# Routes of the second and the last layer inside the attentions of their layers, and other orders on the way into the slots

## The chip, the cores and the metric

The kernel runs on one core of one Trainium2 chip, in one launch. The metric is the device time of that launch in microseconds, as the median of some runs. A core has five engines with a queue of instructions each: TensorE (PE; its weight loads are listed as PEld), VectorE (DVE), ScalarE (ACT), GpSimd (POOL) and SyncE (SP), which only issues DMAs. They wait for each other through semaphores. SBUF is the working memory of 128 partitions, PSUM ("banks") has eight banks, into which TensorE writes.

## The reference, cut to what matters

Four layers stand one after the other; each has an attention (or what takes its place) and an FFN on the same normalised input, and their product is added to the stream. There are 8 x 256 = 2048 tokens of width 128.

```python
x = L0_attn_x                                   # (8, 256, 128)
for each of the four layers:
    xn = _layernorm(x, axis=-1)
    s = attention(xn)
    g = _silu(ffn(xn))
    x = x + s * g

def _L1_attn_ref(...):                          # second layer: squared scores
    q = _apply_rope(_rmsnorm(q, norm_w), cos, sin)
    k = _apply_rope(_rmsnorm(k, norm_w), cos, sin)
    scores = jnp.einsum('bqhd,bkhd->bhqk', q, k)
    pattern = jnp.square(scores / D_HEAD) * causal
    z = jnp.einsum('bhqk,bkhd->bqhd', pattern, v).reshape(B, S, D_MODEL)
    return x + z @ Wo.T * SCALE

def _L1_ffn_ref(...):                           # second layer: two of eight experts
    gate_scores = jax.nn.softmax(jnp.einsum('btc,ce->bte', x, Wg) + bg, axis=-1)
    topk_scores, topk_idx = jax.lax.top_k(gate_scores, TOP_K)
    top_probs = jax.nn.softmax(topk_scores, axis=-1)
    ...

def _L2_ffn_ref(...):                           # third layer: soft slots, 64 experts x 32 slots
    logits = (jnp.einsum('tzd,ed->tze', x, phi_w) + phi_b).reshape(t, z, n, p)
    D = jax.nn.softmax(logits, axis=3)          # dispatch: over the slots of an expert
    C = jax.nn.softmax(logits, axis=2)          # combine: over the experts of a slot
    X_tilde = jnp.einsum('tznp,tzd->npd', D, x)
    ...
    Y = jnp.einsum('tznp,npH->tzH', C, Y_tilde)

def _L3_attn_ref(...):                          # last layer: batch norm over all tokens, then softmax
    xa = jnp.einsum('btc,dc->btd', x, Wm_attn)
    xa = (xa - mean) * jax.lax.rsqrt(var + EPS) * bn_gamma + bn_beta
    ...

def _L3_ffn_ref(...):                           # last layer: one of seven experts, and one shared
    routed = jax.nn.softmax(s_raw_MN[:, :Nr].astype(jnp.float32), axis=-1)
    _, idx_MK = lax.top_k(routed, K - KS)
    ...
```

## The kernel before

Everything is float32. The stream and the normalised tokens `xn` lie in SBUF with the width on the partitions and the 2048 tokens along the row. A stage is a block of code with one program for each engine; all engines meet at its end, and the next stage starts when the last of them is there. `build` lists the stages. Inside a stage each engine runs its instructions in the order in which its program is written, and nothing else sets the order.

A **route** is a stage (`route`, L865) with a tail of small VectorE steps. TensorE makes the logits of 16 blocks of 128 tokens (L911) and transposes the tokens into four banks (L916), ScalarE takes the exponential and stores the turned tokens, VectorE finds the best experts of each token, TensorE counts them (L921, L922), and VectorE works out each token's place in the list of its expert (`count_before`, `to_tiles`). Each VectorE step waits for the one before it (`then`, L963). `send_row` (L491) then has GpSimd write a block's rows to their places in DRAM by indirect DMA, 32 in the second layer and 16 in the last; layer 1 here is the second layer (they are counted from 0), layer 3 the last. In the route of layer 1 GpSimd also clears `big_b` (L952) and copies the turned tokens (L957).

`squared_attention` (L1594) follows the route of layer 1. Its first part is a loop over eight **items** (q and k of four chunks of 512 tokens): TensorE projects (L1676) and turns (L1668), ScalarE squares and scales, GpSimd multiplies by the cosines (L1860), VectorE by the sines (L1813) and adds (L1816); after items 4 and 8 VectorE inverts the mean squares (`invert`). Its second part is a loop over 32 **units** (a sequence and a quarter of the heads): TensorE makes scores (L1701, L1704), ScalarE squares them (L1779), VectorE masks them (L1833), TensorE multiplies by the values (L1716). The scores take turns in six PSUM banks: `take_bank` hands out the next one and `wait_free` has TensorE wait until its last user is done. GpSimd sends the rows when its items are over.

`slots_in` is the way into the slots of layer 2, in 16 blocks of 128 tokens. For a block VectorE takes maxima over an expert's slots (L2648) and over a slot's experts (L2654), subtracts the first for the dispatch weights (L2658) and sums them (L2667); GpSimd subtracts the second for the combine weights (L2692), scales the dispatch weights (L2698) and adds the two halves of the combine weights (L2703), which VectorE then sums (L2678). ScalarE stores the logits of the next block but one from four banks (L2593), takes the exponential for the combine weights (L2601), stores their transposes (L2609) and takes the exponential of the next block's dispatch weights (L2597). TensorE makes logits, transposes and the sums into the slots (L2551).

`batchnorm_attention` follows the route of layer 3: it adds low-rank products to the weights (L2870), projects into twelve tiles (L2878), which ScalarE copies and VectorE takes statistics of (L2908); GpSimd meanwhile sends the rows. Then come `causal_softmax`, `shared_expert` (a stage in which GpSimd has nothing to do) and the experts that read the sent rows.

## Time and profile before

| | us |
|---|---|
| median of 3 runs | 1551.79 (1550.33 to 1552.62) |
| the profiled execution's own time | 1551.08 |
| its span, from the first to the last instruction | 1549.3 |
| route of layer 1 | 377.8 to 405.3 |
| squared attention: items / units | 405.8 to 437 / 437 to 522.8 |
| way into the slots, its 15 full blocks | 1027.6 to 1235.5 |
| route of layer 3 | 1349.4 to 1371.6 |
| batch norm | 1372.1 to 1395.0 |
| causal softmax | 1395.9 to 1430.9 |
| shared expert | 1431.2 to 1455.4 |

Busy over the span are TensorE 76%, VectorE 57%, GpSimd 43% and ScalarE 37%; the granted clock of TensorE is 0.871 of full speed in the mean. All times of the trace count from the span's start. A row of the timeline says when instructions of one line started, how long they took together, and in brackets how long the engine had been idle and who ended that.

### The profile page before, as it was taken

How to read it: one execution, taken by the hardware profiler on the slowest of the kernel's cores; microseconds unless marked ns; L12 is line 12 of the kernel's file. 1: busy time of each engine (PE TensorE's matmuls, PEld its weight loads, DVE VectorE, ACT ScalarE, POOL GpSimd, SP SyncE). 2: the span in 40 equal slices, each digit the busy share in tenths (PEclk: the TensorE clock that was granted, in tenths of full speed). 3: DMA queues.
4: the chain of work that ended last, by engine and by line, in shares of the span. 5: the costliest groups of instructions: out<-in, count | busy, mean ns of one | idle time of the engine just before them, and what ended most of it. 6: DMA issues, size and time to landing. Idle time of an engine off the chain costs nothing. (4 is left out here: it accounts for less than half of the span.)

```text
span 1549.3 us, 22310 instructions
## 1 busy us (share of the span) xinstructions
PE 1177.5 (76%) x8632; PEld 795.8 (51%) x8632; DVE 886.3 (57%) x1502; ACT 580.6 (37%) x1156; POOL 664.7 (43%) x639
## 2 busy tenths in 40 slices
PE   5135869986588688687999997798788669857864
PEld 3013647875365477643555555533333338635554
DVE  2775953333665311267778773379899849355222
ACT  3013113222277444242555554145556540225221
POOL 0016522332245166344555553158677828030162
PEclk8557999997689899898999998589899979968898
DMA  4901002002001255303000000001111238010242
GB/s 167 368 29 43 1 22 62 24 26 60 1 19 40 92 179 176 120 0 137 3 2 3 2 3 2 1 27 81 55 82 82 82 123 338 11 33 1 70 131 92
DMA packets 49580, 107.98 MB, mean 70 GB/s; under 512 B 6147, under 2 KB 35715, under 8 KB 44326
## 3 DMA queue, kind: packets, MB, share of 16 engines
q1 hardware_dynamic: 38838, 74.65, 13.5%
q0 software_dynamic: 10640, 31.93, 6.2%
q8 instruction: 69, 1.13, 0.3%
q14 instruction: 33, 0.27, 0.1%
HBM read 75.92 MB, written 40.32 MB: 75 GB/s over the span
## 5 line engine op out<-in xcount | busy, mean ns | idle before, releaser
L2190 DVE TENSOR_REDUCE work<-banks 128x3 f32<-128x384 f32 x256 | 124.6, 551 | 53.3 <-PE banks L2079 53.3
L493 POOL DMA_INDIRECT slots<-work,slot_of x80 | 78.9, 987 | 146.7 <-SPq L523 68.8
L2147 ACT ACTIVATE work<-banks 128x384 f32<-128x384 f32 x256 | 104.9, 495 | 98.3 <-PE banks L2102 98.3
L2235 POOL TENSOR_SCALAR_AFFINE_SELECT work<-work 128x512 f32<-128x512 f32 x128 | 78.6, 638 | 63.3 <-ACT work L2147 63.3
L1471 PE MATMUL banks<-work 128*128 128x256 f32 x296 | 75.4, 399 | 38.2 <-DMA work<-in_l_rows,work 38.2
L1559 POOL DMA_INDIRECT choice_out<-work x74 | 72.0, 973 | 42.5 <-DVE work L1535 21.3
L2692 POOL TENSOR_TENSOR work<-work 128x2048 f32<-128x2048 f32 x16 | 72.8, 4547 | 27.8 <-DVE work L2658 27.8
L1276 DVE TENSOR_TENSOR work<-work,banks 128x384 f32<-128x384 f32 x64 | 31.2, 488 | 89.2 <-PE banks L1211 77.0
L1471 PEld LDWEIGHTS banks<-work 128*128 128x128 f32 x296 | 55.4, 197 | 51.2 <-issue 26.7
L1288 POOL DMA_INDIRECT choice_out<-work x40 | 38.5, 963 | 94.3 <-DVE work L1268 84.6
L2535 PE MATMUL banks<-big_a,xn 128*128 128x512 f32 x128 | 76.4, 681 | 0.0
L2544 PE MATMUL banks<-const,work 128*128 128x128 f32 x256 | 41.3, 330 | 46.2 <-ACT work L2601 46.2
L2219 POOL TENSOR_TENSOR work<-big_b,const 128x256 f32<-128x256 f32 x64 | 42.7, 671 | 58.6 <-PE banks L2102 58.6
L2544 PEld LDWEIGHTS banks<-const,work 128*128 128x128 f32 x256 | 37.0, 173 | 59.4 <-ACT work L2601 59.4
L2065 PE MATMUL banks<-masked_bf,ident_bf 128*128 128x256 bf16 x256 | 55.2, 285 | 14.8 <-POOL work L2219 6.1
L2593 ACT ACTIVATE work<-banks 128x512 f32<-128x512 f32 x64 | 38.1, 597 | 75.3 <-PE banks L2535 75.2
L2698 POOL TENSOR_TENSOR work<-work 128x2048 f32<-128x2048 f32 x16 | 58.3, 3645 | 15.6 <-DVE work L2669 15.6
L1532 DVE TENSOR_TENSOR work<-banks,work 128x256 f32<-128x256 f32 x23 | 9.8, 425 | 94.7 <-PE banks L1479 94.7
L1833 DVE TENSOR_TENSOR work<-work,const 128x512 f32<-128x512 f32 x64 | 41.9, 697 | 34.5 <-ACT work L1779 34.5
L1779 ACT ACTIVATE work<-banks 128x384 f32<-128x384 f32 x128 | 53.3, 529 | 19.2 <-PE banks L1704 19.0
L1479 PEld LDWEIGHTS banks<-work 128*128 128x128 f32 x480 | 59.2, 192 | 2.0
L2551 PE MATMUL banks<-work,big_a 128*128 128x512 f32 x128 | 60.0, 613 | 0.0
(436 smaller groups left out, 3077.8 us busy)
## 6 DMA issues: line engine op xcount, KB each, us to landing
combine<-big_b SPq DMA_DIRECT2D x16, 1024.0 KB, 3.8
big_a<-combine SPq DMA_DIRECT2D x12, 1024.0 KB, 6.9
work<-choice_out SPq DMA_DIRECT2D x20, 256.0 KB, 4.3
work<-slots SPq DMA_DIRECT2D x37, 130.0 KB, 3.0
big_a<-in_expert_w SPq DMA_DIRECT2D x1, 4096.0 KB, 15.2
big_b<-combine SPq DMA_DIRECT2D x4, 1024.0 KB, 5.9
slots<-in_empty SPq DMA_DIRECT2D x1, 2990.0 KB, 28.6
slots<-in_empty SPq DMA_DIRECT2D x1, 2600.0 KB, 10.5
```

What stands on the lines that cost most here:

```text
L493: return pool.indirect_dma_start(core.dram[f"slots{layer}"], bass.IndirectOffsetOnAxis(ap=core.slot_of[:, n:n + 1], axis=0), core.rows_sen ...
L1471: pe.matmul(pair(m)[:, h, :], lhsT=w1[:, m % RING, h, :], rhs=x_t[:, m % 2, :], start=True, stop=True).then_inc(in_ready, 1)
L1479: mm = pe.matmul(ps[:, OUT_BANK + m % 2, s * D:(s + 1) * D], lhsT=hid[:, m % 2, at:at + P], rhs=w2[:, m % RING, h, :], start=(h == 0 and s ...
L1559: pool.indirect_dma_start(choice_out, bass.IndirectOffsetOnAxis(ap=to, axis=0), y[:, m % LONG, s * D:(s + 1) * D], None).then_inc(y_sent[m ...
L2147: act.activation(pt[:, w % P_RING, g, :], ps[:, banks_of["turned", n], 0:W3], ACT.Exp).then_inc(exp_ready, 1)
L2190: dve.tensor_reduce(m[:, j, g, :], ps[:, banks_of["score", n], 0:W3].rearrange("p (a k) -> p a k", a=3), AX.X, ALU.max, negate=True).then_ ...
L2235: ins = pool.affine_select(a, a, [[0, GROUPS], [1, P]], ALU.is_ge, 0.0, base=0, channel_multiplier=-1)
L2535: pe.matmul(ps[:, bank, :], lhsT=core.xn[:, m * P:(m + 1) * P], rhs=phi[:, part(c)], start=False, stop=True).then_inc(logit_ready, 1)
L2544: mm = pe.transpose(ps[:, bank, b * P:(b + 1) * P], logit[:, n % RING, at:at + P], core.c("ident"))
L2551: mm = pe.matmul(ps[:, SLOT_BANK + c, :], lhsT=xt[:, n * P:(n + 1) * P], rhs=disp[:, n % 2, part(c)], start=(n == 0), stop=(n == BLK - 1), ...
L2692: pool.tensor_tensor(a, a, per_slot(m2[:, m % 2]), ALU.subtract).then_inc(d2_ready, 1)
L2698: pool.tensor_tensor(a, a, per_expert(r1[:, n % 2]), ALU.mult).then_inc(disp_ready, 1)
```

## The change

The route becomes a class, `Route`, whose VectorE program is a generator: it yields after each step, and `advance(steps, n)` issues the next n steps. For layer 0 it still runs as a stage of its own. For layers 1 and 3 the stage is gone from `build`, and its parts stand in other programs:

- In `squared_attention` TensorE's logits and transposes come first; the transposes use four banks that the items use later. VectorE does three steps ahead of the items, three behind each item, and four behind the masks of each unit from the second on, until none is left. Three of the yields behind the last item are empty (HOLD), so the steps that need the count begin in the second unit. The count is put on TensorE behind the scores of the second unit, in the next of the six banks; that bank is free for its next user when VectorE has done step 29. GpSimd copies the tokens before the cosines and sends the rows when the last step is done. Clearing `big_b` goes to the start of the experts of layer 0.
- In `batchnorm_attention` TensorE's front comes first and the count behind the projections; VectorE does four steps first, two behind each of the twelve statistics, nine ahead of the last products, and the rest in the causal softmax, which now has its tiles in `big_a`. GpSimd's sends go to the stage of the shared expert.
- In `slots_in` ScalarE stores two of the four banks, takes the exponential for the combine weights, and stores the other two; GpSimd's addition also waits for VectorE's subtraction of the next block.

```diff
@@ squared_attention @@
+    r = Route(core, 1, take, {"logits": 7, "tokens": (2, 3, 4, 5), "before": None, "in_block": None})
+    SECOND_AT, COUNT_READ, COUNT_AT, BY_ITEM, BY_UNIT, HOLD = 6, 29, 1, 3, 4, 3
...
-            pe.wait_ge({"score": pattern_ready, "out": s_ready, "factor": factor_ready}[kind], count)
+            pe.wait_ge({"score": pattern_ready, "out": s_ready, "factor": factor_ready,
+                        "count": r.step}[kind], count)
...
-            pe.wait_ge(core.loaded["w1"], 16)
+            r.tensor_front(pe)
...
+                if n == 0:
+                    pe.wait_ge(r.tokens_ready, TURNS)
...
+            def count_taken():
+                bank = ps[:, take_bank("count", COUNT_READ), :]
+                wait_free(pe)
+                r.banks["before"], r.banks["in_block"] = bank[:, 0:P], bank[:, P:2 * P]
+                r.tensor_count(pe, r.taken, 1)
...
+                if i == COUNT_AT:
+                    count_taken()
...
-            act.wait_ge(core.loaded["w1"], 16)
+            r.scalar_front(act)
...
+                if n == SECOND_AT:
+                    r.scalar_second(act)
...
+            steps = r.vector(dve, HOLD)
...
+            advance(steps, 3)
...
                 rotated(n)
+                advance(steps, BY_ITEM)
...
+                if i >= 1:
+                    advance(steps, BY_UNIT)
...
+            r.pool_copies(pool)
...
             pool.wait_ge(core.loaded["slots1"], 16)
+            pool.wait_ge(r.step, r.total)
@@ routed_experts, GpSimd @@
+            pool.memset(core.big_b[:, 0:BLK * HEADS * GP], 0.0)
@@ slots_in, ScalarE @@
                 if n + 2 < BLK:
-                    store(n + 2)
+                    store(n + 2, range(NC // 2))
+                exp_combine(n)
+                if n + 2 < BLK:
+                    store(n + 2, range(NC // 2, NC))
                 if n % TB == 0 and n > 0:
                     widen(n // TB - 1)
-                exp_combine(n)
@@ slots_in, GpSimd @@
                 pool.wait_ge(e2_ready, n + 1)
+                if n + 1 < BLK:
+                    pool.wait_ge(d1_ready, n + 2)
@@ batchnorm_attention @@
+    r = Route(core, 3, Area(core, core.big_b, at=1024).take,
+              {"logits": 1, "tokens": (2, 3), "before": ps[:, 1, 0:P], "in_block": ps[:, 1, P:2 * P]})
...
+            r.tensor_front(pe)
             pe.wait_ge(lora_loaded, 64)
...
+            r.tensor_count(pe, r.taken, 1)
-
-        @block.gpsimd
-        def _(pool):
-            pool.wait_ge(core.loaded["slots3"], 16)
-            for n in range(BLK):
-                send_row(pool, core, 3, n).then_inc(rows_in_slots, 16)
...
+            advance(steps[0], 4)
             dve.wait_ge(delta_ready, 1)
...
+                advance(steps[0], 2)
...
+            advance(steps[0], BN_TAIL)
             dve.wait_ge(sd_ready, 1)
@@ causal_softmax, VectorE @@
                     maxima(i + 2)
+                advance(steps, 2)
                 if 0 <= i + 1 < BATCH:
                     weigh(i + 1)
+                advance(steps, 1)
@@ shared_expert @@
+        @block.gpsimd
+        def _(pool):
+            pool.wait_ge(core.loaded["slots3"], 16)
+            for n in range(BLK):
+                send_row(pool, core, 3, n).then_inc(rows_in_slots, 16)
+            pool.wait_ge(rows_in_slots, 16 * BLK)
@@ build @@
-        route(core, 1)
         squared_attention(core)
...
-        route(core, 3)
         batchnorm_attention(core)
```

How this moves instructions shows at three places. The first is VectorE at the start of the items of layer 1. Before (`s` is the values' store, `work<-banks,const` the sines, `big_a<-work` the addition):

```order
L1793 TENSOR_TENSOR work<-small 128x1 x2
L1822 TENSOR_TENSOR s<-banks,rows 128x512
L1813 TENSOR_TENSOR work<-banks,const 128x512
L1816 TENSOR_TENSOR big_a<-work 128x512
L1813 TENSOR_TENSOR work<-banks,const 128x512
L1816 TENSOR_TENSOR big_a<-work 128x512
```

and now, with the route's steps as the rows of 128x128 and 128x16:

```order
L1881 TENSOR_TENSOR work<-small 128x1 x2
L1037 TENSOR_TENSOR work<-banks,rows 128x128
L1040 TENSOR_REDUCE work<-work 128x16
L1043 TENSOR_TENSOR work<-work 128x128
L1911 TENSOR_TENSOR s<-banks,rows 128x512
L1902 TENSOR_TENSOR work<-banks,const 128x512
L1905 TENSOR_TENSOR big_a<-work 128x512
L1046 TENSOR_REDUCE work<-work 128x16
L1047 RECIPROCAL work<-work 128x16
L1048 TENSOR_TENSOR work<-work 128x128
L1902 TENSOR_TENSOR work<-banks,const 128x512
L1905 TENSOR_TENSOR big_a<-work 128x512
```

Three steps moved ahead of the first item and three behind its addition. The second place is ScalarE on the way into the slots, one block of the loop. Before (`work<-banks` are the four stores of logits, the first row of 2048 the exponential for the combine weights, `big_b` the transposes' stores):

```order
L2593 ACTIVATE work<-banks 128x512 x4
L2601 ACTIVATE work<-work 128x2048
L2609 ACTIVATE big_b<-banks 128x512 x4
L2597 ACTIVATE work<-work 128x2048
L2593 ACTIVATE work<-banks 128x512 x4
```

and now:

```order
L2689 ACTIVATE work<-banks 128x512 x2
L2697 ACTIVATE work<-work 128x2048
L2689 ACTIVATE work<-banks 128x512 x2
L2705 ACTIVATE big_b<-banks 128x512 x4
L2693 ACTIVATE work<-work 128x2048
```

The exponential moved between the second and the third store. The third place is VectorE in the batch norm of layer 3. Before (three additions to the weights, a fourth, then the statistics and the last products):

```order
L2904 TENSOR_TENSOR work<-small,banks 128x128 x3
L2905 TENSOR_TENSOR work<-small,banks 128x128
L2908 BN_STATS work<-work 128x6 x12
L2912 BN_AGGR work<-work 128x2 x3
L2914 TENSOR_TENSOR work<-work,small 128x3
```

and now, where the route's tiles lie in `big_b`:

```order
L1043 TENSOR_TENSOR big_b<-big_b 128x112
L3004 TENSOR_TENSOR work<-small,banks 128x128 x3
L3005 TENSOR_TENSOR work<-small,banks 128x128
L3008 BN_STATS work<-work 128x6
L1046 TENSOR_REDUCE big_b<-big_b 128x16
L1047 RECIPROCAL big_b<-big_b 128x16
L3008 BN_STATS work<-work 128x6
L1048 TENSOR_TENSOR big_b<-big_b 128x112
L976 TENSOR_REDUCE big_b<-big_b 128x16
L3008 BN_STATS work<-work 128x6
```

Two steps moved behind each statistics.

## Rows read from the trace of the kernel before

**Rows 1.** The page: span; groups with busy us, mean ns, idle before.

```profile
span 1549.3 us, 22310 instructions
...
L493 POOL DMA_INDIRECT slots<-work,slot_of x80 | 78.9, 987 | 146.7 <-SPq L523 68.8
...
L1833 DVE TENSOR_TENSOR work<-work,const 128x512 f32<-128x512 f32 x64 | 41.9, 697 | 34.5 <-ACT work L1779 34.5
```

**Rows 2.** Stages: window, length; busy PE, PEld, DVE, ACT, POOL; PEclk; DMA.

```profile
405.80:436.90 31.10, 27.04 (x128) 18.33 (x128) 22.66 (x29) 14.05 (x24) 12.27 (x10) 0.88 0.00 1
1027.60:1235.50 207.90, 166.40 (x533) 77.93 (x532) 193.08 (x93) 122.85 (x152) 165.53 (x46) 0.94 0.19 76
1349.40:1372.10 22.70, 11.53 (x52) 10.88 (x52) 12.06 (x56) 2.48 (x5) 0.00 (x0) 0.58 0.00 1
1431.10:1455.60 24.50, 23.43 (x96) 14.20 (x96) 8.28 (x12) 6.06 (x9) 0.00 (x0) 0.93 0.00 1
```

**Rows 3.** Timeline, route of layer 1, PE and DVE: start, us, instruction, idle.

```profile
377.77 6.96 PE L911 MATMUL banks<-small,xn 128*128 128x8 f32 x32 [3.34 <-PEq L206]
384.58 3.65 PE L916 MATMUL banks<-const,xn 128*128 128x128 f32 x16
...
386.16 0.38 DVE L1038 TENSOR_REDUCE work<-work 128x16 f32<-128x128 f32 x1 [0.38 <-ACT work L940]
...
394.09 0.58 DVE L1074 TENSOR_TENSOR work<-work 128x128 f32<-128x128 f32 x1
...
405.11 0.18 DVE L1023 CAST weights_of<-work 128x23 uint32<-128x23 f32 x1
```

**Rows 4.** Timeline, items of layer 1, DVE, POOL and the first scores.

```profile
412.02 0.69 DVE L1813 TENSOR_TENSOR work<-banks,const 128x512 f32<-128x512 f32 x1 [1.71 <-PE banks L1668]
...
412.60 1.27 POOL L1860 TENSOR_TENSOR work<-big_a,const 128x512 f32<-128x512 f32 x1 [1.89 <-ACT big_a L1760]
...
412.74 1.67 DVE L1816 TENSOR_TENSOR big_a<-work 128x512 f32<-128x512 f32 x1
...
436.99 1.24 PE L1701 MATMUL banks<-work,big_a 32*128 32x256 f32 x8 [4.12 <-DVE work L1800]
```

**Rows 5.** Timeline, units of layer 1: third unit's masks, fourth's first scores.

```profile
444.70 1.29 DVE L1833 TENSOR_TENSOR work<-work,const 128x512 f32<-128x512 f32 x2 [0.90 <-ACT work L1779]
...
445.82 1.24 PE L1701 MATMUL banks<-work,big_a 32*128 32x256 f32 x8
```

**Rows 6.** Timeline, way into the slots: POOL and DVE in three blocks.

```profile
1034.13 4.42 POOL L2703 TENSOR_TENSOR work<-work 128x1024 f32<-128x1024 f32 x1
...
1105.66 2.27 DVE L2648 TENSOR_REDUCE work<-work 128x64 f32<-128x2048 f32 x1
1105.89 2.37 POOL L2703 TENSOR_TENSOR work<-work 128x1024 f32<-128x1024 f32 x1 [2.31 <-ACT work L2601]
...
1108.23 4.53 POOL L2692 TENSOR_TENSOR work<-work 128x2048 f32<-128x2048 f32 x1
...
1113.63 3.59 DVE L2654 TENSOR_REDUCE work<-work 128x32 f32<-128x2048 f32 x1
...
1117.14 2.44 DVE L2658 TENSOR_TENSOR work<-work 128x2048 f32<-128x2048 f32 x1
```

**Rows 7.** Timeline, route and batch norm of layer 3, PE and DVE.

```profile
1357.99 0.34 DVE L1038 TENSOR_REDUCE work<-work 128x16 f32<-128x112 f32 x1 [0.38 <-ACT work L940]
...
1369.09 0.37 DVE L1015 TENSOR_REDUCE work<-work 128x16 f32<-128x128 f32 x1
...
1376.16 1.65 PE L2870 MATMUL banks<-work 64*128 64x128 f32 x6 [12.08 <-DMA work<-in_lora_proj_b]
...
1379.37 12.66 PE L2878 MATMUL banks<-xn,work 128*128 128x512 f32 x24 [1.14 <-DVE work L2905]
...
1382.12 0.69 DVE L2908 BATCH_NORM_STATS2 work<-work 128x6 f32<-128x512 f32 x1 [2.79 <-ACT work L2892]
...
1394.84 0.16 DVE L2918 TENSOR_TENSOR work<-small,work 128x3 f32<-128x3 f32 x1
```

522 lines of the change are left out of this document (289 added, 233 removed).

## The prediction

> **What bounds the kernel now.** I began with the page: the span is 1549.3 us [rows 1], and no engine fills it. So I read the stages, which follow one another with all engines meeting at each end: the busy time by stage shows what each waits on [rows 2]. The route of layer 3 is a stage of 22.7 us in which TensorE works 11.53 and VectorE 12.06: one engine waits for the other, and ScalarE and GpSimd do next to nothing. The route of layer 1 is the same: its first matmul starts at 377.77 and its last VectorE step ends at 405.29 [rows 3]. The projections of layer 1 behind it last 31.1 us with VectorE busy 22.66 [rows 2]. The way into the slots is VectorE's: of 207.9 us, 193.08 are busy, for 15 blocks [rows 2], and the timeline of one block says what stands in the remaining 1 us [rows 6]. The reader should see three different things: two stages that are chains of small steps beside idle engines, and one that is almost full already.
>
> **Layer 1, what is removed.** The stage of the route ends with the next one's start at 405.80 [rows 2, 3]. Its TensorE front stays, now ahead of the projections on the same queue: 6.96 us of logits, then transposes to 384.58 + 3.65 = 388.23 [rows 3]. So the projections start 405.8 - 388.2 = 17.6 us earlier. The cost lies on VectorE. Three steps come while it would wait for the first projection anyway, at no cost: if that cover were gone they would cost the 1.4 us from the first logit step (some 384.8, behind the logits) to 386.16. The next 22 instructions run from 386.16 to 394.67, 8.5 us, of which some 1.2 are four products that take 0.58 beside GpSimd's copies instead of 0.29, and some 0.3 a wait for an exponential: 7.0 us to be placed in the eight items [rows 3]. There VectorE runs from 412.02 to the first scores at 436.99, 25.0 us, with some 21.5 busy (22.66 less an estimated 1.2 for three instructions ahead of 412.02 and for what follows the scores' start), so 3.5 are free [rows 2, 4].
>
> Beside these items GpSimd multiplies by the cosines, eight times 1.27 us. An addition of VectorE that meets one took 1.67 us, where the product ahead of it, as large but reading PSUM, took 0.69: 0.98 more [rows 4]. Each new group of three steps stands right behind such an addition, whose end also releases a cosine two items on; most groups have a product with both inputs in SBUF. The extra cost is between 0 (no group meets one) and 8 x 0.98 = 7.8 us; I take 4.3, a little above the middle, since four or five groups should meet one. The items then end 7.0 + 4.3 - 3.5 = 7.8 us later relative to their start, and the first scores come 17.6 - 7.8 = 9.8 us earlier.
>
> The Trainium skill has a rule here that speaks against the change: by SBUF — State Buffer, section "Who interferes with whom", a VectorE instruction with two SBUF inputs and a GpSimd instruction that reads SBUF hold a shared pair of ports one after the other, and the second waits for the whole of the first. The trace agrees at its one place: the addition issued at 412.74 lasts until 414.41, and the cosine beside it ends at 413.87 [rows 4]. By that rule taken at its worst, a wait of a full cosine at each of eight groups, the term would be 8 x 1.27 = 10.2 us instead of 4.3, and the first scores would come 3.9 us earlier instead of 9.8.
>
> **Layer 1, behind the items.** The last 29 steps go into the loop over units, four behind the masks of each unit from the second on; they took 405.29 - 394.67 = 10.6 us with their wait for the count [rows 3]. VectorE's idle time ahead of the masks is 34.5 us for 32 units, 1.08 each [rows 1]; four steps are 0.8 to 1.6 us, so in units 5 to 7 they no longer fit. TensorE's scores run ahead of the masks by some two units, which absorbs most: I put 1.3 us for what is passed on. And there is a new wait. The count takes one of the six score banks, and the matmul that uses this bank next, the first scores of the fourth unit, waits for step 29; behind it on TensorE stand the values of the second unit, a transpose and all later scores. Before, that matmul started at 445.82, as the masks of the third unit (444.70 + 1.29) ended [rows 5]; now these start some 0.7 late (four steps ahead of them) and three further steps (1.0 us) come between: 1.9 us. The row sends wait for the last step, in about the ninth unit, then take 32 x 0.99 us [rows 1] and have the other 23 units beside them. The clearing of big_b goes to the start of layer 0's experts, where GpSimd has nothing to do yet; if that cover were gone it would cost those 7 us. Layer 1 gains 9.8 - 1.9 - 1.3 = 6.6 us. Its bounds: +4.3 and +1.3 if nothing is met and all is absorbed (12.2); -3.5 if every group meets a cosine and -7.4 if the 10.6 us of the last steps lie wholly in the path (-4.3).
>
> **Layer 3.** The stage of 22.7 us goes, TensorE's front of 10.5 stays: it ends at about 1349.45 + 10.5 = 1359.9. The lora products and their additions take 1379.37 - 1376.16 = 3.2 us; their inputs, for which the first product waited, have landed long before by then [rows 7]. The projections start at 1363.1 and the first statistics 1382.12 - 1379.37 = 2.75 us later, at 1365.8 [rows 7]. From there VectorE is the chain. It does twelve statistics at 0.69, 0.72 with an estimated handover, 8.6 us, and the route's steps from 1357.99 to 1369.09, 11.1 us, which contain the wait for the count [rows 7]. Before, 8.3 of the 12.9 us from the first statistics to the stage's end were statistics, so they kept step with ScalarE's copies; with 11.1 us more they can't. 1365.8 + 8.6 + 11.1 = 1385.5, and an estimated 1.1 for the aggregation and the last three products (six instructions; the last takes 0.16): 1386.6 where it was 1395.0 [rows 7]. The gain is 8.4. The granted clock was 0.58 of full speed in the route's stage [rows 2]; were it at the upper level (2.4 GHz) from the start of these projections, which now follow without a pause, up to 1 us more, an estimate from the 2.75. Eight steps (some 2.5 us) remain for the causal softmax, in its first three rounds, where VectorE waits for scores; I put 0.3 for them. 8.5 us in all, between 6 (these steps in the path) and 10.
>
> The sixteen row sends leave this stage for that of the shared expert, on GpSimd alone. That stage lasts 24.5 us with GpSimd idle throughout [rows 2], the sends are 16 x 0.99 = 15.8 us of work [rows 1]. They fit unless pauses and the landing add more than 8.7 us; I put nothing, and up to 2 us in the range.
>
> **Way into the slots.** ScalarE's exponential for the combine weights now stands behind two of the four stores instead of all four, and GpSimd's addition behind it additionally waits for VectorE's subtraction of the next block. Before, 15 blocks took 207.9 us, 13.86 each; VectorE's own work is 193.08 / 15 = 12.87 [rows 2]. With the exponential two stores earlier, the loop that stays is: subtraction (2.44), GpSimd's addition (2.37), its shift (4.53), VectorE's maximum (3.59) [rows 6], together 12.93, with handovers 13.0. Behind the addition is queued GpSimd's shift, for which VectorE's maximum waits, so this loop is new and nearly as long as VectorE's own work. Both at once can't be met exactly; I take 13.2 a block, 198.0 us: 9.9 saved. Bounds: 0, if TensorE still sets the pace, and 14.8, if VectorE never waits. Where the addition fell on the subtraction it took 4.42 us [rows 6]; the new wait ends that, which shortens GpSimd's queue but by itself nothing on VectorE.
>
> **The sum.** 6.6 + 8.5 + 9.9 = 25.0 us from the profiled execution's own 1551.08, so 1526.1; the median of the runs shown stands 0.7 above it: 1526.8, forecast 1527. What a measurement of this kernel can tell from no change is about 0.2%, 3.1 us.
>
> **Rivals.** (1) *The steps in layer 1 are paid in full.* All groups meet a cosine, and the steps among the units lie in the path: layer 1 gives -4.3, the rest 18.4, so 1551.8 - 14.1 = 1538. For it: 0.58 instead of 0.29 beside copies [rows 3]; the bank that waits for step 29. Against: the idle 1.08 a unit [rows 1]. By the page named above this would be nearer than my middle value. (2) *The slots keep their pace*, since TensorE's chain, not the order on ScalarE, sets it: 1551.8 - 15.1 = 1537. For it: TensorE is busy 166.40 of 207.9 us [rows 2]. Against: VectorE alone fills 93%. (3) *Slower: GpSimd's addition is held by the reduction that now always runs beside it.* It would end after 2.27 + 2.37 = 4.64 us, the new loop would be 15.2 a block, 228 us, 20.1 more than now, and with the 15.1 of the routes the time is 1551.8 + 5.0 = 1557. It decides from about 4.3 us for the addition on. Against it: at 1105.89 that addition ran beside the same reduction (1105.66, 2.27 us) in 2.37 [rows 6].
>
> **How the numbers follow.** Forecast 0.73; rival 1 0.12, rival 2 0.08, rival 3 0.04; 0.03 for several shortfalls together that leave nothing to be measured. The forecast's own range is 1518 (most terms near their better bounds) to about 1536; rivals 1 and 2 lie at 1537 and 1538 and are taken in with a margin for 1540. Faster by over 0.2%: 0.73 + 0.12 + 0.08 = 0.93; within: 0.03; slower: 0.04.
>
> **What would show it.** In the profile of the changed kernel: first scores of layer 1 some 37 to 41 us after its first transposes' end at 388; route products of 0.6 to 1.3 us where GpSimd's cosines lie; the first scores of the fourth unit waiting for VectorE's reduction; in layer 3 statistics 1.4 us apart, the stage ending some 37 us after the logits start; sends inside the shared expert's stage, which stays at 24.5; blocks of 13.0 to 13.4 us in the slots, additions on GpSimd at 2.37 throughout. I am wrong if the units of layer 1 get longer than the 85.9 us they take now by more than 5, or the blocks of the slots stay above 13.7.

## The result

| | before | changed | forecast |
|---|---|---|---|
| median of the runs, us | 1552.2 | 1515.6 | 1527 |
| range of the runs | 1550.3 to 1553.8 | 1514.3 to 1520.7 | 1518 to 1540 |
| profiled execution, its span | 1551.08, 1549.3 | 1514.35, 1512.6 | 1526.1 |

The ratio of the runs is 0.9771, 95% interval [0.9745, 0.9797]: that is some 35.5 us faster, where 25.0 were forecast. The direction was right; the time lies 2.4 us under the range. Run again later, unaltered, beside the kernel before (`after_again` below), the ratio was 0.979 [0.9755, 0.9825] and the median 1518.8 us, just inside the range.

Taken apart at the stages' ends in the traces, in us (from the end of a norm means from its last VectorE instruction):

| stretch | before | changed | changed, run again | gain forecast |
|---|---|---|---|---|
| layer 1, end of the norm to the attention's end | 146.4 | 135.9 | 136.9 | 6.6 |
| way into the slots, whole stage | 245.0 | 234.6 | 237.4 | 9.9 |
| of it the 15 blocks | 207.9 | 199.7 | 199.7 | 9.9 |
| layer 3, end of the norm to the batch norm's end | 47.1 | 33.3 | 36.8 | 8.5 |
| causal softmax | 34.9 | 34.1 | 35.0 | -0.3, in the 8.5 |
| shared expert to the next stage | 24.5 | 24.2 | 24.5 | 0 |

So the blocks of the slots gave 8.2 us, 1.7 less than forecast, layer 1 gave 3 to 4 us more, and layer 3 gave 2 to 5 us more, by an amount that two profiles of the same program don't agree on. Another 0.6 us came behind the batch norm: the softmax began 0.95 us after its end before the change, when GpSimd's sends still ended there, and 0.31 us after it now.

### The profile page after: what moved, and what is told of

The parts are those of the page before. It is cut to its first block and busy times, and to the rows that moved or that the text cites. A ratio compares the mean times of both kernels' runs of the same rounds, so it can differ in the third digit from the quotient of the medians.

```text
span 1512.6 us, 22292 instructions
## 1 busy us (share of the span) xinstructions
PE 1175.1 (78%) x8632; PEld 795.5 (53%) x8632; DVE 880.0 (58%) x1502; ACT 579.7 (38%) x1156; POOL 657.4 (43%) x639
## 5 line engine op out<-in xcount | busy, mean ns | idle before, releaser
L1538 PE MATMUL banks<-work 128*128 128x256 f32 x296 | 80.7, 421 | 34.9 <-DMA work<-in_l_rows,work 33.8
L1538 PEld LDWEIGHTS banks<-work 128*128 128x128 f32 x296 | 59.0, 210 | 48.6 <-issue 23.4
L2640 PEld LDWEIGHTS banks<-const,work 128*128 128x128 f32 x256 | 36.8, 172 | 47.8 <-ACT work L2697 47.8
L1546 PEld LDWEIGHTS banks<-work 128*128 128x128 f32 x480 | 59.5, 193 | 2.1
L1546 PE MATMUL banks<-work 128*128 128x128 f32 x480 | 59.7, 276 | 0.0
```

What stands on the lines that cost most here:

```text
L1538: pe.matmul(pair(m)[:, h, :], lhsT=w1[:, m % RING, h, :], rhs=x_t[:, m % 2, :], start=True, stop=True).then_inc(in_ready, 1)
L1546: mm = pe.matmul(ps[:, OUT_BANK + m % 2, s * D:(s + 1) * D], lhsT=hid[:, m % 2, at:at + P], rhs=w2[:, m % RING, h, :], start=(h == 0 and s ...
L2640: mm = pe.transpose(ps[:, bank, b * P:(b + 1) * P], logit[:, n % RING, at:at + P], core.c("ident"))
```

## The profile after

The stages of the changed kernel, by the view of busy times in windows (columns: window, length; busy PE, PEld, DVE, ACT, POOL with counts; granted clock as a share of the upper level, 2.4 GHz; DMA share; GB/s). In order: items of layer 1, units of layer 1, blocks of the slots, front and lora products of layer 3, its projections with statistics, causal softmax, shared expert.

```profile
388.10:422.40 34.30, 27.40 (x131) 18.28 (x130) 29.08 (x49) 14.79 (x26) 13.47 (x12) 0.85 0.00 0
422.40:512.40 90.00, 75.66 (x1052) 49.83 (x1052) 55.74 (x119) 62.75 (x156) 35.41 (x34) 0.88 0.08 26
1014.80:1214.50 199.70, 168.22 (x532) 78.17 (x531) 191.85 (x94) 121.55 (x152) 157.50 (x46) 0.93 0.19 79
1327.10:1341.50 14.40, 11.45 (x56) 10.72 (x56) 2.06 (x8) 2.43 (x5) 0.00 (x0) 0.64 0.05 15
1341.50:1360.40 18.90, 11.28 (x28) 5.00 (x28) 15.46 (x60) 7.58 (x14) 0.00 (x0) 0.88 0.00 0
1360.70:1394.80 34.10, 28.02 (x128) 18.97 (x128) 21.86 (x78) 20.38 (x56) 0.00 (x0) 0.87 0.00 1
1395.00:1417.60 22.60, 21.73 (x96) 13.60 (x96) 8.27 (x12) 6.06 (x9) 15.42 (x16) 1.00 0.15 48
```

Against [rows 2]: the items last 34.3 us instead of 31.1, with VectorE busy 29.08 instead of 22.66; the route's 22 steps therefore added 6.4 us of work, of which 3.2 went into idle time. The block loop of the slots is 96% VectorE. The sixteen sends (POOL 15.42) lie in the shared expert's stage.

**Items of layer 1.** VectorE's timeline (columns: start, us, engine, line, operation, tiles, count, idle before with its releaser): a rotation's product and addition, then route steps.

```profile
392.74 0.69 DVE L1902 TENSOR_TENSOR work<-banks,const 128x512 f32<-128x512 f32 x1 [1.03 <-PE banks L1742]
393.46 1.66 DVE L1905 TENSOR_TENSOR big_a<-work 128x512 f32<-128x512 f32 x1
...
395.74 0.29 DVE L1048 TENSOR_TENSOR work<-work 128x128 f32<-128x128 f32 x1
...
411.23 1.25 DVE L980 TENSOR_TENSOR work<-work 128x128 f32<-128x128 f32 x1
...
414.42 1.18 DVE L1072 TENSOR_TENSOR work<-work 128x16 f32<-128x16 f32 x1
```

GpSimd's timeline beside the last two:

```profile
411.06 1.26 POOL L1954 TENSOR_TENSOR work<-big_a,const 128x512 f32<-128x512 f32 x1 [0.69 <-DVE big_a L1905]
414.30 1.27 POOL L1954 TENSOR_TENSOR work<-big_a,const 128x512 f32<-128x512 f32 x1 [1.97 <-ACT big_a L1844]
```

Two of the 22 steps met a cosine, and each lasted until just behind its end (411.23 + 1.25 = 412.48 against 412.32; a 16-element product took 1.18 us instead of the 0.17 it took in the route's stage). By the Trainium skill's page SBUF — State Buffer, section "Who interferes with whom", a VectorE instruction with two SBUF inputs contends with a GpSimd instruction that reads SBUF, for a pair of ports that is an exclusive lock. These two rows agree. The steps paid 0.96 and 1.01 us, the prediction's price of one meeting. But it happened twice, not in four or five groups, and the eight additions together took 7.65 us where they took 8.65 before. The two steps paid 2.0 us, the additions 1.0 less: net 1.0.

**Units of layer 1.** TensorE's timeline: first unit's scores, the count, the wait of the fourth unit's scores.

```profile
422.39 1.24 PE L1777 MATMUL banks<-work,big_a 32*128 32x256 f32 x8 [4.53 <-DVE work L1889]
...
426.54 0.80 PE L924 MATMUL banks<-small,const 128*128 128x128 f32 x2
427.13 0.63 PE L925 MATMUL banks<-small,const 128*128 128x128 f32 x2
...
433.82 0.71 PE L1777 MATMUL banks<-work,big_a 32*128 32x256 f32 x8 [2.32 <-DVE work L1008]
```

The new wait is there, for step 29 (L1008), as forecast. From the first unit's masks to a later unit's, against before the change: third unit 0.9 us late, fourth 2.0, ninth 5.5, from the twelfth on 4.5 to 5.0.

**Layer 3.** VectorE's timeline at the first statistics and at the end:

```profile
1343.33 0.69 DVE L3008 BATCH_NORM_STATS2 work<-work 128x6 f32<-128x512 f32 x1 [1.85 <-ACT work L2990]
1343.94 0.33 DVE L1046 TENSOR_REDUCE big_b<-big_b 128x16 f32<-128x112 f32 x1
1344.30 0.25 DVE L1047 RECIPROCAL big_b<-big_b 128x16 f32<-128x16 f32 x1
1344.47 0.64 DVE L3008 BATCH_NORM_STATS2 work<-work 128x6 f32<-128x512 f32 x1
1345.02 0.25 DVE L1048 TENSOR_TENSOR big_b<-big_b 128x112 f32<-128x112 f32 x1
...
1360.23 0.16 DVE L3020 TENSOR_TENSOR work<-small,work 128x3 f32<-128x3 f32 x1
```

An instruction that needn't wait for the one ahead starts 0.08 us before that one's end (1343.94 against 1343.33 + 0.69), one that must wait 0.03 behind it (1344.30 against 1343.94 + 0.33). By the Trainium skill's page VectorE: DVE Perf Modes, section "The DRAIN you can't avoid", a chain of eight copies took as long with a semaphore behind each as with one behind the last, and a next operation that is not held starts earlier. The rows here show a difference of 0.11 us between an instruction that must wait and one that needn't, and for these instructions the measurement decides. Over the first six groups a statistics and its two steps take 1.12 us; 1.4 was forecast. From the first statistics to the end 17.1 us, forecast 20.8.

## The experiments

Before the first of them stood three theories of the missing ten microseconds: the steps are cheaper among other instructions than one behind the other (lock and waits were priced too high); TensorE's clock is higher because TensorE no longer stands idle through the routes; or the parts help each other.

### One part undone at a time

`route1_stage`, `route3_stage` and `slots_old` are the changed kernel with one part as before. The cores of the edits:

```diff
+        route_stage(core, 1)
         squared_attention(core)      # without the steps
```

```diff
+        route_stage(core, 3)
         batchnorm_attention(core)    # without the steps, sends here
```

```diff
-                    store(n + 2, range(NC // 2))
-                exp_combine(n)
-                if n + 2 < BLK:
-                    store(n + 2, range(NC // 2, NC))
+                    store(n + 2)
...
+                exp_combine(n)
...
-                if n + 1 < BLK:
-                    pool.wait_ge(d1_ready, n + 2)
```

> The changed kernel with the route of layer 1 as a stage of its own again, ahead of the attention, with the clearing of big_b in it; layer 3 and the slots stay changed. If the traces' stages add up (layer 1: from 523.10 to 512.67 at the attention's end), this costs 10.4 us: 1526. If the 6.6 us of the prediction were right for layer 1 and the rest of the gain came from what follows it, 1522. If the parts lean on each other (the clock or the sends of layer 1 reach into later stages), the stages behind layer 1 change too, by more than 0.5 us.

> The changed kernel with layer 3 as before: the route a stage, the sends in the batch norm's stage. From the stages of the two traces (107.8 us from the end of the norm to the first loads of the routed experts before, 92.2 now) it costs 15.6 us: 1531. By the prediction's 8.5 us it would be 1524. It also says whether the causal softmax (34.9 before, 34.05 now) and the shared expert (24.2 before, 22.5 now) owe their gain to the route's place: then both go back; if they gained from something else, both stay.

> The changed kernel with the old orders in the way into the slots (four stores ahead of the exponential, no wait for the subtraction on GpSimd). By the traces that part gave 10.5 us (245.0 to 234.6): 1526, blocks of 13.8 to 13.9 us. The prediction had 9.9. If the routes' new places had helped the slots, less comes back than 10.

Measured: 0.988 [0.9828, 0.9932], 0.9895 [0.9867, 0.9923] and 0.9847 [0.9814, 0.988] of the kernel before. The intervals are too wide to share out 10 us, the stages are not: layer 1 went back to 146.2, layer 3 to 47.2, the slots' stage to 245.0 (blocks 208.0), each in the kernel that undid it alone. Layer 1 stayed at 136.6 to 137.0 in the other two. So the parts add up, and none helps another. But one stage moved that nobody had touched: in `route1_stage` layer 3 took 36.9 us where it took 33.3 in the changed kernel and in `slots_old`. And the softmax (34.9) and the shared expert (22.7) of `route3_stage` didn't go back together: what they owe, they owe not to the route's place.

### TensorE kept busy, no step moved

```diff
             mm.then_inc(tokens_turned, 1)
+            if layer != 0:
+                fill(4 if layer == 1 else 3)   # 128x512 matmuls into a bank that nothing reads
...
                 count(taken, 1)
+                fill(9 if layer == 1 else 7)
```

(five more stand ahead of the lora products.)

> The kernel before, with matmuls added on TensorE alone, into a PSUM bank that nothing reads: in the route of layer 1 four behind the transposes and nine behind the count, in that of layer 3 three and seven, and five ahead of the lora products. No step is moved. Theory of the clock: part of what the prediction missed is that TensorE no longer stands idle through the routes, so that the work behind them starts at the higher granted clock. Then the first rotation of layer 1 comes 4.6 us behind the attention's start instead of 6.2, the first statistics of layer 3 come 1.8 us behind the first projection instead of 2.75, the causal softmax takes 34.0 instead of 34.9 and the shared expert 22.5 instead of 24.2: some 5 to 6 us, 1546 to 1547. Rival: the gain is in the steps alone, nothing of this moves, 1552 or more.

Measured: 0.9968 [0.9945, 0.9991], some 5 us faster than the kernel before with 28 matmuls more. TensorE's timeline at the lora products and projections, which began with 1.65 us and took 12.66 us in [rows 7]:

```profile
1371.09 0.93 PE L2881 MATMUL banks<-work 64*128 64x128 f32 x6
1371.86 0.38 PE L2882 MATMUL banks<-work 64*128 64x128 f32 x2
1373.38 10.57 PE L2889 MATMUL banks<-xn,work 128*128 128x512 f32 x24 [1.14 <-DVE work L2916]
```

The first statistics come 1.8 us behind the first projection (2.75 before), layer 1's first rotation 3.8 behind the attention's start (6.2 before, 4.6 in the changed kernel). Layer 1 took 144.0 us instead of 146.4, layer 3 from the norm's end to the batch norm's end 44.2 instead of 47.1, the softmax 34.5 instead of 34.9, the shared expert 22.5 instead of 24.2. But the softmax began only 0.3 us earlier behind the norm (47.8 us instead of 48.1), because GpSimd's sends, which stayed in the batch norm's stage, now ended last there (the last was issued by 1387.3, the batch norm ended at 1386.9, the softmax began at 1390.5). So the stages give 2.4 + 0.3 + 0.4 + 1.7 = 4.8 us, about the whole that was expected, though not from the terms that were. The blocks of the slots, untouched, took 210.0 us.

### The same program again

> The changed kernel once more, unaltered. In the runs so far the granted clock came back to its upper level 10 to 15 us behind the end of layer 3's norm in some kernels (after, slots_old, steps_ahead, slots_old_stores: 33.3 us from the norm's end to the batch norm's) and 20 to 25 us behind it in others (route1_stage, slots_no_wait, count_early, together: 36.7 to 36.9), all with the same program there. If that is chance, not code, this run shows either of the two numbers and nothing between; if it is the code of the other stages, it shows 33.3 as the first profile of this kernel did. Whole time 1512 to 1521.

Measured: 0.979 [0.9755, 0.9825]. The three stages of layer 3 (norm's end to batch norm's end, softmax, shared expert), to be held against the last four rows of the changed kernel's first profile:

```profile
1327.60:1364.40 36.80, 26.66 (x84) 17.84 (x84) 17.76 (x69) 10.05 (x19) 0.00 (x0) 0.65 0.02 6
1364.70:1399.60 34.90, 28.68 (x128) 19.28 (x128) 21.84 (x78) 20.19 (x56) 0.00 (x0) 0.83 0.00 1
1400.00:1424.20 24.20, 23.39 (x96) 14.12 (x96) 8.28 (x12) 5.98 (x9) 15.42 (x16) 0.93 0.14 45
```

36.8, 34.9 and 24.2 us with the same instructions that took 33.3, 34.1 and 22.5. The clock fell to its lower level (1.2 GHz) at the front in every kernel with 3.6 us without a matmul ahead of it. Where layer 3 is changed it came back to 2.4 GHz either at the lora products (granted 0.81 from 10 to 15 us behind the norm's end in the first profile) or in the projections (0.50 there in the second, and 0.86 from 20 to 25 us). The same program does both. Of the 6 us between the three stages 4.6 reach the kernel's time, since with the sends in it the stage of the shared expert ends 24.2 and 24.5 us after its start; they are chance, and the forecast could not have known them.

Layer 1 has the same chance in it. Eight profiles of this study have the changed layer 1 unaltered, from 135.9 to 137.0 us. In five of them (`route3_stage`, `slots_old`, `steps_behind`, `slots_old_stores`, `after_fill`) the first rotation came 3.7 to 3.8 us behind the first projection, the first scores 33.3 to 33.4 us, and the last twelve units took 33.3 to 33.4 us at a granted 0.84. In the three others the first rotation came after 4.6 to 4.8 us, the first scores after 34.3 to 34.4, and the last twelve units took 31.5 to 31.7 us at 0.93.

### Two matmuls in the idle time ahead of the front

```diff
             n.variance(pe, 3)
+            for _ in range(2):
+                pe.matmul(ps[:, 0, :], lhsT=core.c("mean"), rhs=core.x[:, 0:TW], start=True, stop=True)
```

> The changed kernel with two 128x512 matmuls whose result nothing reads behind the last one of the norm ahead of layer 3, where TensorE stands idle for 3.6 us. If this idle time is what brings the clock down at the head of layer 3 (0.66 in the first 5 us, 0.50 in the next five, in every kernel so far), the front's 10.7 us get shorter and the stage comes to 33 us or less; if the narrow matmuls of the front bring it down, the first 10 us stay at 0.5 to 0.66 and nothing changes but chance (33.3 or 36.8).

Measured: 0.9779 [0.9742, 0.9817]. TensorE's timeline, the front's logits, here and then in the changed kernel:

```profile
1328.40 4.46 PE L910 MATMUL banks<-small,xn 128*128 128x8 f32 x32 [1.87 <-PEq L209]
```

```profile
1328.64 6.90 PE L910 MATMUL banks<-small,xn 128*128 128x8 f32 x32 [3.60 <-PEq L209]
```

With 1.87 us idle instead of 3.60 the clock held over most of the logits (granted 0.93 over the first 5 us, 0.67 in the changed kernel), and the logits took 2.4 us less. Then it fell to 0.50 all the same, over the front's narrow matmuls, and came back in the projections: 33.9 us for the stage, 2.8 less than in the second profile, where it came back there too. The whole time is too coarse to show it. So both halves of the expectation were half right: the idle time starts the fall here, and without it the fall comes later, not never.

### Steps of layer 1 ahead of their item

```diff
-                rotated(n)
                 advance(steps, BY_ITEM)
+                rotated(n)
```

> The changed kernel with each group of three route steps of layer 1 ahead of its item's two rotation instructions instead of behind them. Theory of the lock: behind the addition a group mostly falls into the time between two of GpSimd's cosine products (in the changed kernel two of the instructions met one, and paid 1.0 us each); ahead of the rotation it falls onto the cosine of its own item. Then several products of the groups take 1.0 to 1.3 us instead of 0.29, and the stretch from the first projection to the first scores, 34.3 us now, gets 2.5 to 5 us longer. Rival: the place doesn't matter, since the steps use up idle time of VectorE wherever they stand: 34.3 within 0.6. In the whole time at most 0.3%, so the stretch decides.

Measured: 0.9799 [0.9772, 0.9826], and the stretch went the other way, from 34.3 to 418.04 - 385.66 = 32.4 us. The first rotation came 3.9 us behind the first projection here, so the partners are the five profiles with 33.3 to 33.4: the place of the steps is worth 1.0 us, the rest is the clock's. VectorE's timeline, the four steps that met a cosine, and the first rotation, which no longer has idle time ahead of it:

```profile
388.90 0.73 DVE L1048 TENSOR_TENSOR work<-work 128x128 f32<-128x128 f32 x1
389.56 0.68 DVE L1902 TENSOR_TENSOR work<-banks,const 128x512 f32<-128x512 f32 x1
...
405.24 0.94 DVE L980 TENSOR_TENSOR work<-work 128x128 f32<-128x128 f32 x1
...
408.12 1.03 DVE L1072 TENSOR_TENSOR work<-work 128x16 f32<-128x16 f32 x1
...
411.00 1.04 DVE L1079 TENSOR_TENSOR work<-work 128x128 f32<-128x128 f32 x1
```

The first half of the theory holds: twice as many steps met a cosine, and paid 2.7 us together instead of 2.0. The second half, that this lengthens the stretch, falls, for two reasons. The eight additions took 7.1 us instead of 7.6, so that the lock cost hardly more in sum: VectorE is busy for 29.15 us in the stretch, 29.01 in `route3_stage`. And the first item's three steps now stand where VectorE waits for TensorE's first rotation (1.03 us idle at 392.74 in the changed kernel). The waits themselves were not free: only the first of the four met the cosine that its own item's addition needs.

### Steps of layer 3 in one piece

```diff
-                advance(steps[0], 2)
+            advance(steps[0], 24)      # behind the loop over the statistics
```

> The changed kernel with the 24 route steps of layer 3 that stand two by two behind the twelve statistics put in one piece behind the last of them. Theory: what the prediction missed in this stage is that a step which waits for the one ahead of it costs little where a statistics instruction lies between: two steps and a statistics take 1.1 us in the changed kernel, where 0.72 and two steps at 0.32 make 1.36. In one piece the steps pay for each wait again, and for the count of TensorE (1.2 us): the statistics end about 20.5 us behind the start of the front plus 4.9 for the steps to the count, 1.2, 2.6, 3.4 for the rest, so the stage from the norm's end takes 38 to 39 us, where it is 33.3 at the higher clock and 36.9 where the clock rose late. Rival: the statistics wait for TensorE and ScalarE anyway and the order on VectorE is worth less than 1 us.

Measured: 0.9862 [0.9833, 0.9891]; 42.3 us from the norm's end to the batch norm's end, where 38 to 39 were expected. The clock came back late here, so the partner is `route1_stage` with 36.9: 5.3 us longer, which is the 5 to 6 that were expected above 33.3. VectorE's timeline:

```profile
1362.96 0.32 DVE L1046 TENSOR_REDUCE big_b<-big_b 128x16 f32<-128x112 f32 x1
...
1367.64 0.23 DVE L1059 COPY big_b<-big_b 128x128 f32<-128x128 f32 x1
1369.20 0.27 DVE L987 COPY big_b<-banks 128x120 f32<-128x120 f32 x1 [1.33 <-issue]
...
1374.63 0.16 DVE L3020 TENSOR_TENSOR work<-small,work 128x3 f32<-128x3 f32 x1
```

In one piece the steps and the end of the stage take 11.8 us, near the forecast's 11.1 + 1.1. That sum was the price of the steps as a chain; among the statistics they cost less, since the wait for the step ahead and a part of the wait for TensorE's count have other work beside them (of 1.33 us ahead of L987 0.82 stay idle in the changed kernel). They also fill the gaps between the statistics, which by themselves come 0.86 us apart and last 0.69.

### The two halves of the slots' change

```diff
-                if n + 1 < BLK:
-                    pool.wait_ge(d1_ready, n + 2)
```

> The changed kernel without the wait for VectorE's subtraction ahead of GpSimd's addition in the way into the slots; ScalarE's new order stays. The prediction said that the wait by itself gives nothing on VectorE: then the stage takes 234.6 to 236.6 us as now, with some additions of 4.4 us that cost nothing. Rival: the wait is what keeps the blocks even, and without it they go back towards 13.8 each, 240 us or more.

> The changed kernel with ScalarE's old order in the way into the slots (four stores, the widening, then the exponential) and with GpSimd's new wait. If ScalarE's order is the whole gain, the stage takes 245 us, 13.8 to 13.9 a block, and the kernel 1525. Rival: half or more of the gain comes from the wait: 240 or less.

Measured: 0.9788 [0.9756, 0.982] without the wait, 0.9857 [0.9822, 0.9893] with the old stores. With the old stores the stage is back at 245.6 us and the blocks at 208.6: ScalarE's order is the whole gain. Without the wait the blocks take 195.8 us, less than the 199.7 with it, so that this order alone saves 12.1 us in the blocks. GpSimd's timeline without the wait, addition and shift:

```profile
1039.63 4.42 POOL L2801 TENSOR_TENSOR work<-work 128x1024 f32<-128x1024 f32 x1
1044.01 4.53 POOL L2790 TENSOR_TENSOR work<-work 128x2048 f32<-128x2048 f32 x1
```

VectorE in the changed kernel, the reduction that waits for the addition:

```profile
1052.37 1.94 DVE L2776 TENSOR_REDUCE work<-work 128x32 f32<-128x1024 f32 x1 [0.34 <-POOL work L2803]
```

The addition beside the subtraction takes 4.42 us instead of 2.37 and nobody is late for it; with the wait VectorE waits 0.33 us in every block. Blocks that hold no reciprocal are 13.13 us apart with the wait and 12.85 without: the wait costs about 4 us. It is not the third rival's cause: with the wait every addition takes 2.4 us.

### The count of layer 1 ahead of the first scores

```diff
-                if i == COUNT_AT:
-                    count_taken()
...
+            count_taken()              # ahead of the wait for the inversion
             pe.wait_ge(inv_ready, 2)
...
+            advance(steps, 7)          # ahead of the first masks
```

> The changed kernel with the count of layer 1 on TensorE ahead of the first scores, where TensorE waits 4.5 us for the inversion, and its seven VectorE steps (the last that reads the count's bank among them) ahead of the first masks, where VectorE waits 2.4 us; four steps a unit from then on as before. Theory: of the 4.6 us by which the units are longer than before the change, 2.0 are there at the fourth unit and come from the count's matmuls among the scores (0.9) and from the fourth unit's scores waiting for step 29 (1.1). Then the fourth unit's masks come 8.9 to 9.1 us after the first's (10.9 now, 8.9 before the change), while the steps of the next units still delay the masks: 76.9 to the last unit's masks becomes 74 to 75.5, and the stretch from the norm's end to the attention's end 133.5 to 135 us (135.9 now). Rival: the delay is VectorE's steps alone, and comes back in full behind the fourth unit.

> As count_early, with two steps a unit instead of four, over eleven units. VectorE's idle time ahead of the masks is 0.6 to 0.9 us in most units and two steps take about 0.6: the units should then be as before the change, 77 to 77.7 us from the first masks to the last, and the attention end 131.5 to 133 us behind the norm (135.9 now). If it stays at 134 or more, it is not the number of steps in a unit that delays the masks.

Measured: 0.9779 [0.9753, 0.9805] and 0.9794 [0.977, 0.9819]. The fourth unit's masks came 9.8 us behind the first's in both (10.9 in the changed kernel, 8.9 before it): half of what was expected. TensorE's timeline in `count_early_two` says why:

```profile
415.58 0.77 PE L924 MATMUL banks<-small,const 128*128 128x128 f32 x2 [2.18 <-DVE small L1083]
...
421.32 0.80 PE L1785 MATMUL banks<-work,big_a 32*128 32x256 f32 x3 [1.21 <-DVE work L1008]
```

The count itself is free there, but its bank now comes round in the second unit, whose scores wait 1.2 us for step 29. Behind that the two kernels part. With four steps a unit the eighth unit's masks come 2.7 us later behind the first's than before the change and the twelfth's 1.7, with two 1.2 and 1.1. So the number of steps in a unit counts, as the prediction had it, but for less than the whole says. Layer 1 took 135.3 us with four and 132.3 with two, and the last unit's masks came 80.9 and 77.7 us behind the first's (76.9 before the change). Of this difference 2.1 us lie in the last twelve units, where neither kernel has a step left and the granted clock was 0.84 and 0.95.

### Versions put together

> A version put together from what the runs showed: layer 1 as in count_early_two with each group of three ahead of its item (32.4 instead of 34.3 us to the first scores in steps_ahead), no wait of GpSimd for the subtraction in the slots (blocks of 12.85 instead of 13.13 in slots_no_wait), and the sixteen sends of layer 3 in the causal softmax's stage behind the last step instead of the shared expert's (there the next stage starts 1.7 us behind the last matmul's result, as the last send has to land). Expected against the changed kernel: 2.0 + 3.5 to 4.5 + 3 to 4 + 1.5, so 10 to 12 us, 1504 to 1506. If the sends slow the softmax (34.05 us), its stage says so.

> As together, and of the nine steps of layer 3's route behind the aggregations seven go into the causal softmax: twelve steps stand ahead of its first maxima, where VectorE waits 4.3 us for the first scores, the last three behind as before. VectorE then waits only for ScalarE's logarithm and exponential (0.5 us before the change): 1.5 to 2 us less from the norm to the batch norm's end (33.3 at the higher clock, 36.8 at the late one, becomes 31.5 or 35), the softmax unchanged. Against the changed kernel 12 to 14 us, 1502 to 1504.

> As together_tail, with the count of layer 1 in the bank of the second sequence's values, which is free until the fifth unit, instead of one of the six score banks. In count_early and count_early_two the third unit's masks still came 0.9 us late, since the second unit's scores waited 1.2 us for step 29. Without that wait the third and fourth units' masks come as before the change (4.4 and 8.9 us behind the first), 0.9 us less for layer 1; against together_tail 1 us less, 1503.

> together_bank with the two matmuls of after_fill. If they bring the clock up earlier at the head of layer 3, 1.5 to 3.5 us less than together_bank from the norm's end to the batch norm's end; if not, the same.

| kernel | ratio to the kernel before, interval | median, us | layer 1 | slots' stage | layer 3, norm to batch norm | shared expert to next stage |
|---|---|---|---|---|---|---|
| `together` | 0.9732 [0.9709, 0.9755] | 1508.7 | 132.6 | 233.8 | 36.9 | 22.8 |
| `together_tail` | 0.9697 [0.9673, 0.9721] | 1504.3 | 132.4 | 233.8 | 35.4 | 22.8 |
| `together_bank` | 0.9728 [0.9697, 0.9759] | 1506.4 | 129.9 | 230.8 | 35.3 | 22.8 |
| `together_bank_fill` | 0.9672 [0.9638, 0.9706] | 1500.8 | 129.6 | 230.9 | 32.4 | 22.8 |

What came as expected: the wait of GpSimd gone, the sends behind the last step in the softmax (which stays at 33.9 to 34.4; the next stage starts 0.3 us behind the shared expert instead of 1.7), seven steps moved to where VectorE waits for the first scores (1.5 us), the count in a bank of its own (third unit's masks 0.2 us early instead of 0.9 late). The two matmuls of `after_fill` took 2.8 us off layer 3 (32.4 instead of 35.3), in the middle of what was expected. What didn't: `together` and `together_bank` stayed some 3 us above the times expected of them. Layer 1 took 132.6 us in `together`, no less than in `count_early_two`. Its first scores came 0.75 us earlier behind the first projection, but its last twelve units, which hold no step, took 33.3 us at a granted 0.84 where they took 31.5 at 0.95. With the bank of its own layer 1 took 129.9 and 129.6 us, 2.5 to 3.0 less where 0.9 was expected; how much of that is the clock's was not separated. The best of these is 0.9672 of the kernel before, with an interval that lies clear below the changed kernel's 0.9771 [0.9745, 0.9797] and 0.979 [0.9755, 0.9825].

## Why the prediction missed

**The direction, and the layout of the sum, held.** Three parts, each on a path, each independent of the others: the undone parts show it. The stage of layer 1's route gave 17.8 us against 17.6 (388.10 - 376.51 = 11.6 to the first projection, 29.4 before). ScalarE's exponential was the whole cause in the slots. What was costed at nothing (big_b's clearing) cost nothing.

**Layer 1, "I take 4.3": the term that failed first.** The items end 34.3 - 31.1 = 3.2 us later relative to their start, not 7.8. Forecast were 7.0 for the steps, 4.3 for the lock, 3.5 of idle time taken up. Measured: 6.4 us more of busy time, of which the lock is 1.0 and the steps 5.4, and 3.2 us less of idle time. The price of a meeting was right. Wrong were the number of groups that meet a cosine, two instead of four or five, and what the sum left out: the additions, which meet the same cosines, paid 1.0 us less. And of the idle time 1.6 us went without a step in it: the first rotation came 4.6 us behind the first projection instead of 6.2, which `before_warm` shows to be the clock's. The units went the other way: 1.9 + 1.3 were forecast, 4.2 measured (90.0 against 85.8 us). The 1.9 at the fourth unit is 2.0, from the count's matmuls among the scores and the bank's wait together; what the steps pass on behind it is 2.2 and not 1.3. `count_early` and `count_early_two` show that the number of steps in a unit matters, not that it is all of this. In the five profiles where the clock came back earlier the items cost 2.2 us and the units some 6, so that the two sizes are this profile's, and their sum is what holds.

**Layer 3, "8.6 us, and the route's steps ..., 11.1 us": the term that failed most.** The durations of a chain were added to those of the statistics as if the chain's waits stayed. From the first statistics to the end 20.8 us were forecast, 17.1 measured, 18.2 to 18.4 where the clock came back late as it did before the change. So some 2.5 us are the chain's; `steps_behind` restores it, and the stage gets 5.3 us longer. The rest is the clock, which was named ("up to 1 us more", of which the 8.5 holds some 0.4 without saying so) and undersized: from the first lora product to the first statistics it took 4.0 us in the first profile, 5.9 in the second, 5.96 before. The upper bound of 10 was too low for both profiles: 47.13 - 36.75 = 10.4 in the second. The sends, "up to 2 us in the range", cost 1.5 where the shared expert took 22.5 us and nothing where it took 24.2. Two of the prediction's signs failed with these terms: the first scores of layer 1 came 34 us behind the transposes instead of 37 to 41, and layer 3's stage ended 31.7 us after its logits began instead of 37.

**Slots, "13.2 a block".** 13.31 measured, 8.2 us in the blocks; the stage's further 2.2 us lie in its head, which two profiles of the same program put at 20.5 and 22.8 us (22.8 before the change). The loop through GpSimd's addition is there and sets the pace, with additions of 2.37 throughout, as written. What was missed is that without the wait the mean is 13.05: "both at once can't be met exactly" was put down to the work, and it is the wait.

**The rivals.** The first (all steps paid in full) fell at the items, the second fell at the blocks. The third fell at the additions: none is held by the reduction, as all take 2.37 us instead of 4.64. What the new wait does cost, 0.28 us a block, comes from the loop that the forecast itself had named.

**The range.** Both large terms had their errors on the same side. Each added the steps' prices to the stretch and left out what fell away beside them: locks that fewer steps met and that the additions no longer paid, and waits that other work fills. The clock's share in layer 1 and layer 3 was chance, and went the same way in the first profile. With this profile's 10.5 us for layer 1, 13.8 + 0.9 for layer 3 with its softmax and 10.4 for the slots, the sum gives 1551.8 - 35.6 = 1516.2. That the time falls outside the range and not just inside, as in the second series, is within what chance moves; the two terms are wrong in both.

## What to carry to other kernels

A chain of small dependent steps costs its full length only as a chain: interleaved with independent work on the same engine, count the engine's issue spacing (here 0.61 us for a statistics of 0.69, and some 0.5 for two steps), not the chain's. What a lock with another engine costs is a sum over all instructions that can meet it: where new steps paid 2.0 us, the old ones paid 1.0 less. And before a few microseconds are put down to a change, look at the granted clock of that stretch in a second profile of the same program.

## What the runs showed of the hardware

TensorE's granted clock at the head of layer 3 fell in every kernel, behind 3.6 us without a matmul or, with 1.9 us, later in the narrow matmuls of the front. With the changed layer 3 it came back at one of two places that the same program chose differently from run to run: 3.4 us in that stage, 4.6 us of the kernel's time with the two stages behind it. Layer 1 showed the same, with 1 us at the items and 2 us the other way in the last units. Matmuls with no use, put where TensorE stands idle, made the kernel before 0.3% faster. A GpSimd addition that a VectorE subtraction held for 2 us cost nothing, and the wait that avoided the meeting cost 4 us in all: what an engine off the path loses to a lock need not be won back. What decides between the two places where the clock comes back stays open.
